# Preparing the first heads of an attention: other lags, another order of the last steps, and six projection halves done earlier

**Profiler page.** How to read it: one execution, slowest core, us unless ns; L and a number is a source line. 1 busy time by engine, 2 the same in 40 slices (tenths; PEclk the granted TensorE clock), 3 DMA queues, 4 the chain that set the end, 5 groups by cost and what they waited for, 6 DMA issues and landing times. The chain is left out here.

```text
span 763.3 us, 13907 instructions
## 1 busy us (share of the span) xinstructions
PE 679.0 (89%) x5313; PEld 529.1 (69%) x5313; DVE 501.2 (66%) x922; ACT 369.1 (48%) x695; POOL 287.3 (38%) x230
## 2 busy tenths in 40 slices
PE   4885699988999889999799898989888889999997
PEld 2774377764677656787555565589745789999986
DVE  4777557866677766778568973326943547677774
ACT  2455145655556655566555555206721534444441
POOL 1375147855586755778554643310001000000000
PEclk9996599999999999999899999979999899999999
DMA  9462822324322135322077451133400304453300
GB/s 256 114 241 67 183 53 61 70 45 103 88 66 65 43 82 123 72 57 54 21 178 193 108 156 56 3 140 113 120 1 24 100 20 143 135 145 130 115 1 27
DMA packets 49086, 71.97 MB, mean 94 GB/s; under 512 B 18414, under 2 KB 30110, under 8 KB 48894
## 3 DMA queue, kind: packets, MB, share of 16 engines
q1 hardware_dynamic: 43710, 64.81, 32.1%
q10 hardware_dynamic: 5312, 6.29, 3.2%
HBM read 40.79 MB, written 5.00 MB: 60 GB/s over the span
## 5 line engine op out<-in xcount | busy, mean ns | idle before, releaser
L536 POOL TENSOR_TENSOR probs_room<-probs_room 128x512 f32<-128x512 f32 x128 | 167.5, 1326 | 149.0 <-PE ps_o L1131 126.4
L635 ACT ACTIVATE probs_room<-ps_e 128x512 f32<-128x512 f32 x256 | 149.5, 599 | 128.1 <-PE ps_e L1111 121.9
L737 DVE TENSOR_REDUCE row_max<-ps_m 128x1 f32<-128x512 f32 (+1 forms) x256 | 169.8, 684 | 58.8 <-PE ps_m L1082 56.3
L1082 PE MATMUL ps_m<-k_stack,q_group 96*128 96x512 f32 (+1 forms) x256 | 118.3, 472 | 14.4 <-DVE row_max L737 9.4
L1111 PE MATMUL ps_e<-q_group,k_stack 99*128 99x256 f32 x512 | 111.0, 304 | 4.0 <-DVE q_group L751 1.8
L1111 PEld LDWEIGHTS ps_e<-q_group,k_stack 99*128 99x128 f32 x512 | 90.9, 197 | 27.6 <-issue 12.1
L507 POOL TENSOR_TENSOR k_rstd<-k_var,minus_half 128x16 f32<-128x16 f32 x32 | 93.8, 2931 | 2.5
L1082 PEld LDWEIGHTS ps_m<-k_stack,q_group 96*128 96x128 f32 x256 | 50.2, 200 | 43.8 <-DVE row_max L737 21.5
L1131 PE MATMUL ps_o<-probs_room,ones_hd 128*32 128x256 f32 x512 | 52.5, 399 | 0.4 <-POOL probs_room L536 0.4
L1121 PE MATMUL ps_o<-probs_room,v_new 128*32 128x256 f32 x512 | 41.5, 419 | 0.0
L971 PE MATMUL ps_kt<-w_group,ctx_T_hi 128*128 128x256 f32 x216 | 39.6, 286 | 0.0
(11 more groups left out here) (357 smaller groups left out, 1429.0 us busy)
## 6 DMA issues: line engine op xcount, KB each, us to landing
k_stack<-k_T_hi SPq DMA_DIRECT2D x128, 128.0 KB, 2.4
k_stack<-k_T_lo SPq DMA_DIRECT2D x64, 128.0 KB, 2.4
down_rows<-L_ffn_down_proj_w SPq DMA_DIRECT2D x8, 704.0 KB
v<-ctx SPq DMA_DIRECT2D x8, 512.0 KB, 5.3
gate_rows<-L_ffn_gate_proj_w SPq DMA_DIRECT2D x8, 512.0 KB, 3.9
up_rows<-L_ffn_up_proj_w SPq DMA_DIRECT2D x8, 512.0 KB, 5.3
x<-L_attn_W_in ACTq DMA_DIRECT2D x14, 256.0 KB, 3.3
w_scratch<-k_stack SPq DMA_DIRECT2D x1, 2048.0 KB, 8.9
```

Source lines behind the costliest of these rows:

```text
L536: pool.tensor_tensor(prs[:, pair % 2, :], probs(n * UN + 2 * j), probs(n * UN + 2 * j + 1), ALU.add).then_inc(s["pair_ready"], 1)
L635: act.activation(probs(i), ps_e[u % 2][:], ACT.Exp).then_inc(s["p_ready"], 1)
L737: dve.reduce_max(mx[:, t, kb:kb + 1], ps_m[u % 2][:, 0:keys_in(kb)], AX.X).then_inc(s["mx_ready"], 1)
L1082: pe.matmul(ps_m[u % 2][:, 0:m], qg[0:3 * HD, h, t * P:(t + 1) * P], kst[h % 2][0:3 * HD, kb * BK:kb * BK + m], start=True, stop=True).the ...
```

**Old kernel.**

| what | value |
|---|---|
| time, median of 3 (lowest to highest) | 762.68 us (762.41 to 764.03) |
| the profiled execution's own time | 765.06 us |
| its span in the trace | 763.3 us |
| PE busy over the span | 679.0 us (89%) |
| DVE busy | 501.2 us (66%) |
| ACT busy | 369.1 us (48%) |
| POOL busy | 287.3 us (38%) |
| granted TensorE clock, mean over the span | 0.945 of full |

**Computes.**

```python
def _ln(t, w, b):
    m = jnp.mean(t, axis=-1, keepdims=True)
    v = jnp.var(t, axis=-1, keepdims=True)
    return (t - m) * jax.lax.rsqrt(v + EPS) * w + b

def _attn(q, k, v):
    s = jnp.einsum('bhqd,bhkd->bhqk', q, k) * SCALE
    p = jax.nn.softmax(s, axis=-1)
    return jnp.einsum('bhqk,bhkd->bhqd', p, v)
...
q = _ln((x @ Wq + bq).reshape(b, s1, H, HD), qn_w, qn_b)
kv = jnp.concatenate([y_main @ Wk + bk, y_main @ Wv + bv], axis=-1)
kv = kv.reshape(b, s2, H, 2 * HD)
k = _ln(kv[..., :HD], kn_w, kn_b)
v = kv[..., HD:]
...
ctx = ctx + DCA_WEIGHT * ctx_dca
return ctx @ Wo + bo
```

**Change tried.**

- Loop of group 0: the lags from a block's second half to its steps go from 2, 3, 6, 7, 8, 9 to 1, 2, 5, 5, 5, 6 halves; DVE's order in a step is changed; the first four maxima are taken within the loop, at its last two steps.
- Tail: the steps that are left are written out one by one in a new order, on PE, DVE and ACT.
- Six halves of group 1 (`EARLY = 6`) are projected and evicted in this tail, not in units 6 to 19 of group 0's attention.
- The queries of head 0 are copied from SBUF to SBUF, not through DRAM; the steps that make the queries stand later in the loop (8 to 11, not 5 to 8).
- The DMA queue has another order: group 1's weights early; the stack of head 1 is started before head 0's last chunk.

The diff, cut to its core:

```diff
-        def kv_bank(k, first):
-            return KVB[k % 2] if first else ring[use_of[0, k] % 2]
+        def kv_bank(gp, k):
+            return KVB[k % 2] if gp == 0 or early(gp, k) else ring[use_of[0, k] % 2]
+        def early(gp, k):
+            return gp == 1 and k < EARLY
...
-        SQ, RED, NORM, TURN, HIGH, LOW = 2, 3, 6, 7, 8, 9
-        FIRST_MAX = HV - 1
+        SQ, RED, NORM, TURN, HIGH, LOW = 1, 2, 5, 5, 5, 6
+        EARLY = 6
...
+        def first_maxima(k):
+            return {HV - 2: (0, 1), HV - 1: (2, 3)}.get(k, ())
...
 (sync: the DMA queue)
+            stack_chunk(0)
+            sp.wait_ge(s["w_out"], 32)
+            load_group_weights(sp, keep, w_scr, b_scr, 1)
             sp.wait_ge(s["qTl_ready"], 1)
             for i, part in enumerate((qTh, qTh, qTl)):
+                sp.dma_start(two_part(qg[i * HD:(i + 1) * HD, 0, :]), two_part(part[0:HD, 0:LQ])).then_inc(q_in[0], 16)
+            for i, part in enumerate((qTh, qTh, qTl)):
                 sp.dma_start(q_scr[i], two_part(part)).then_inc(s["q_out"], 16)
+            stack_chunk(1)
             sp.wait_ge(s["q_out"], 48)
-            load_head_queries(sp, keep, q_scr, 0, 0)
-            for c in range(NC4):
-                sp.wait_ge(s["kthi_ready"], 2 * (c + 1))
-                stack_high(sp, 0, c)
-                sp.wait_ge(s["ktlo_ready"], 2 * (c + 1))
-                stack_low(sp, 0, c)
-                if c == 0:
-                    for h in range(1, G):
-                        load_head_queries(sp, keep, q_scr, 0, h)
+            for h in range(1, G):
+                load_head_queries(sp, keep, q_scr, 0, h)
             sp.dma_start(d_scr, keep.ctxT[:]).then_inc(keep.d_out, 16)
-            sp.wait_ge(s["w_out"], 32)
-            load_group_weights(sp, keep, w_scr, b_scr, 1)
+            stack_chunk(2)
             sp.wait_ge(s["kv_ps"], HV)
             constant_rows(1)
-            for c in range(NC4):
+            stack(sp, 1, 0)
+            stack_chunk(3)
+            for c in range(1, NC4):
                 stack(sp, 1, c)
...
 (scalar)
+            high(0, NB - 2, True)
+            values(1, 0)
+            high(0, NB - 1, True)
+            for k in range(1, EARLY):
+                values(1, k)
...
 (vector)
-            for k in range(FIRST_MAX + MXU):
-                project(0, k if k < HV else None, at(k, RED), at(k, NORM), at(k, LOW), True)
+            for k in range(HV):
+                if at(k, RED) is not None:
+                    reduce(0, at(k, RED))
+                if at(k, NORM) is not None:
+                    norm(0, at(k, NORM))
+                queries(k)
+                for m in first_maxima(k):
+                    row_max(0, m)
+                evacuate(0, k)
+                if at(k, LOW) is not None:
+                    low(0, at(k, LOW), True)
                 if k + CTX_AHEAD < CHUNKS:
                     ctx_low(k + CTX_AHEAD)
-                queries(k)
-                if 0 <= k - FIRST_MAX < MXU:
-                    row_max(0, k - FIRST_MAX)
+            norm(0, NB - 2)
+            reduce(0, NB - 1)
+            low(0, NB - 3, True)
+            row_max(0, 4)
+            row_max(0, 5)
+            low(0, NB - 2, True)
+            norm(0, NB - 1)
+            evacuate(1, 0)
+            row_max(0, 6)
+            row_max(0, 7)
+            evacuate(1, 1)
+            low(0, NB - 1, True)
+            for m in range(8, 12):
+                row_max(0, m)
+            evacuate(1, 2)
+            evacuate(1, 3)
+            row_max(0, 12)
+            row_max(0, 13)
+            evacuate(1, 4)
+            row_max(0, 14)
+            row_max(0, 15)
             minus_max(0)
             max_rows(0, 0)
+            evacuate(1, 5)
...
 (tensor)
+            project(1, 0)
+            turn(0, NB - 2, True)
+            max_unit(0, 0, 0, 4)
+            max_unit(0, 0, 0, 5)
+            project(1, 1)
+            max_unit(0, 0, 0, 6)
+            max_unit(0, 0, 0, 7)
+            turn(0, NB - 1, True)
+            for k in (2, 3):
+                project(1, k)
+                max_unit(0, 0, 0, 4 + 2 * k)
+                max_unit(0, 0, 0, 5 + 2 * k)
+            max_unit(0, 0, 0, 12)
+            max_unit(0, 0, 0, 13)
+            project(1, 4)
+            max_unit(0, 0, 0, 14)
+            max_unit(0, 0, 0, 15)
+            project(1, 5)
             pe.wait_ge(s["rows"], 5)
             turn_max(0)
             pe.wait_ge(s["kthi_ready"], NB)
             group(0, True)
```

More of the change, by code:

```diff
@@ L290, in attend, with half_at @@
         SCALE_AT = (10, 14, 22, 26, 34, 38, 42, 46)
-        def half_at(t):
-            return HALF_AT.index(t) if t in HALF_AT else None
+        def half_at(g, t):
+            return HALF_AT.index(t) if t in HALF_AT and not early(g + 1, HALF_AT.index(t)) else None
+        def first_maxima(k):
+            return {HV - 2: (0, 1), HV - 1: (2, 3)}.get(k, ())
         def block_at(t, lag):
@@ L409, in constant_rows, with stack_chunk @@
                 sp.dma_start(two_part(kst[i][3 * HD:3 * HD + 1, KEYS:]), nrow[:]).then_inc(rows_in[i], 16)
+            def stack_chunk(c):
+                sp.wait_ge(s["kthi_ready"], 2 * (c + 1))
+                stack_high(sp, 0, c)
+                sp.wait_ge(s["ktlo_ready"], 2 * (c + 1))
+                stack_low(sp, 0, c)
             def load_context(b):
@@ L494, in _ @@
                                         pattern=[[-1, HD]], channel_multiplier=1))
[L495 to L498, removed]
             def key_scale(gp, b):
@@ L522, in _ @@
                 key_scale(0, b)
+                if b < 2:
+                    part = slice(b * H, (b + 1) * H)
+                    pool.wait_ge(s["qvar_ready"], 1)
+                    pool.tensor_tensor(qrs[:, part], qv[:, part], mhalf[:], ALU.pow).then_inc(s["qpow_ready"], 1)
             for n in range(NG * G):
@@ L539, in _, with values @@
         def _(act):
-            def values(gp, hv, first):
+            def values(gp, hv):
                 act.wait_ge(s["kv_evac"], gp * HV + hv + 1)
@@ L544, in values @@
                     act.wait_ge(s["pv_ready"], (gp - 1) * G * UN)
-                src = kv_bank(hv, first)[:].rearrange("p (t h e) -> p t h e", t=2, e=2 * HD)
+                src = kv_bank(gp, hv)[:].rearrange("p (t h e) -> p t h e", t=2, e=2 * HD)
                 act.activation(values_of[gp % 2][:, 2 * hv:2 * hv + 2, :].rearrange("p t (h d) -> p t h d", d=HD), src[:, :, :, HD:], ACT.Copy).then_inc(s["v_evac"], 1)
@@ L559, in high @@
                     act.wait_ge(s["q_out"], 48)
+                    act.wait_ge(q_in[0], 48)
                 act.wait_ge(s["kt_ps"], gp * NB + b + 1)
@@ L598, in queries @@
                     act.activation(qsq, q, ACT.Square).then_inc(s["qsq_ready"], 1)
-                if k == 7:
+                if k in (9, 10):
+                    i = k - 9
                     act.wait_ge(s["par_ready"], 1)
[L601 to L605, removed]
+                    act.wait_ge(s["qT_ps"], i + 1)
+                    src = ps_m[i][:].rearrange("p (g l) -> p g l", g=2)
+                    for dst in (qT[:, 2 * i:2 * i + 2, :], qTh.rearrange("p (g l) -> p g l", g=NG)[:, 2 * i:2 * i + 2, :]):
+                        act.activation(dst, src, ACT.Identity, bias=qn[:, 1:2], scale=qn[:, 0:1]).then_inc(s["qT_ready"], 1)
             def dca_act(t):
@@ L646, in group @@
                             high(g + 1, norm_at(t, 2), False)
-                        if more and half_at(t) is not None:
-                            values(g + 1, half_at(t), False)
+                        if more and half_at(g, t) is not None:
+                            values(g + 1, half_at(g, t))
                         if more and block_at(t, 1) is not None:
@@ L670, in _ @@
             act.wait_ge(keep.kn_in, 16 * 2 * G)
-            for k in range(2 * NB + LOW):
+            for k in range(HV):
                 if k + CTX_AHEAD < CHUNKS:
@@ L674, in _ @@
                 queries(k)
-                if k < HV:
-                    values(0, k, True)
+                values(0, k)
                 if at(k, SQ) is not None:
@@ L689, in _, with evacuate @@
         def _(dve):
-            def evacuate(gp, hv, first):
+            def evacuate(gp, hv):
                 dve.wait_ge(s["kv_ps"], gp * HV + hv + 1)
-                src = kv_bank(hv, first)[:].rearrange("p (t h e) -> p t h e", t=2, e=2 * HD)
-                bias = bc((bk[:, 0:P] if first else bg[:]).rearrange("p (h d) -> p h d", d=HD), 1, 2)
-                if hv % 2 == 0 and not (first and hv // 2 < KR):
+                src = kv_bank(gp, hv)[:].rearrange("p (t h e) -> p t h e", t=2, e=2 * HD)
+                bias = bc((bg[:] if gp else bk[:, 0:P]).rearrange("p (h d) -> p h d", d=HD), 1, 2)
+                if hv % 2 == 0 and (gp or hv // 2 >= KR):
                     dve.wait_ge(s["kn_ready"], gp * NB + hv // 2 - KR + 1)
@@ L715, in low, with project @@
```

(41 more changed lines are left out.)

**Predicted.** TensorE was taken to wait for the last blocks' chain in the tail and to bound group 0's attention. Gains of 7.5 (halves), 3 (stack), 1 (tail) and 1.5 (clock) sum to 13 us: 749.5 us, range 742 to 758.

**Effect.** Run time went down by 1.3%.

The changed kernel takes 751.87 us (median of 4, 747.54 to 757.91), the kernel before 763.12 us (median of 4, 762.41 to 764.03). The ratio is 0.9872, with a 95% interval of 0.9825 to 0.992: about 10 us, 1.3% faster. Timed again beside the last experiment it was 0.9855 (0.979 to 0.9919); of the six executions then, two, the profiled one of 760.23 us among them, were over 1.5% longer than the fastest and are not in that ratio.

A forecast was written before the change was run, and what follows sets the result against it.

The forecast's parts named there:

- The halves: Group 0's attention, bound by TensorE: six halves of 1.44 us leave it, 8.6 us, counted as 7.5 us.
- the clock: From 90 to 100 us: a denser tail brings full clock back sooner, worth up to 4.5 us, counted as 1.5.
- The stack of head 1: After the first scores: begun earlier, it should remove TensorE's wait of 2.98 us, counted as 3 us.
- a tail that is through sooner: Tail: last block through about 3 us sooner, partly eaten by halves, evictions and stack DMAs; counted as 1 us.
- The other side: Tail stays at half clock, halves take 2.88 us each, first scores 12 us later; about 764.5 us; chance of slower 0.08.
- Nothing later fills the gap: The 13 us gain lies at the chain's start, ahead of three more groups, and is not lost later.

The follow-up runs named there:

- the last experiment: Kernel before with only the DMA queue order changed: group 1's weights, constant rows, head 1's first stack chunk ahead of head 0's last chunk; 761.81 us, ratio 1.0004.

**Why the prediction was right.**

The prediction of 749.5 us (742 to 758) was 13 us under the time before, the sum of four terms. The measured time is 751.87 us. The main cause of the gain is that six projection halves moved from group 0's attention, where TensorE is the bound, into the tail of the preparation, where it waited. With everything else of the change in place and the halves back in group 0's attention, the kernel took 758.87 us, a ratio of 0.997 to the kernel before, with an interval that holds 1; with the halves in the tail the ratio was 0.9872 and 0.9855.

Counted in the profiles from TensorE's first projection half to the copy of head 3's maxima (each head has such a mark, and its scores follow it), the changed kernel gained 12.9 us. Of these, 4.5 us are the moved work, 3.0 us the clock that the halves' matmuls kept up in the tail, 3.8 us the rest of the change, and 1.6 us a clock that happened to stay up behind head 2.

That 13 us predicted and 12.9 us counted agree so well is luck in part. The halves were put 3.0 us too high and the clock 1.5 us too low, and the 1.6 us belong to no term. The measured times show about 10 to 11 us. The mechanisms were the right ones but for the tail, whose first scores did not come sooner.

- **The halves: predicted 7.5, measured 4.5 us.** Six halves of 1.44 us are 8.6 us; the prediction took off 1.1 us because GpSimd comes close to bounding there, and should have taken off 4.1. The measure is a kernel that does the halves' matmuls in the tail and the halves again in group 0, against the changed kernel, both at a clock of 1.00. Three halves (4.3 us) left the stretch from head 0's mark to head 1's, and it was 3.6 us shorter. Three left the stretch from head 1's mark to head 2's, and it was only 1.4 us shorter; this second stretch in windows, for the kernel with the matmuls done twice and for the changed kernel:

```profile
106.00:132.00 26.00, 25.36 (x234) 20.01 (x234) 18.58 (x35) 16.02 (x32) 20.20 (x16) 1.00 0.30 66
```

```profile
103.00:128.00 25.00, 23.22 (x203) 16.31 (x202) 17.87 (x32) 14.85 (x29) 21.70 (x15) 1.00 0.32 72
```

TensorE's busy time falls from 25.36 of 26 us to 23.22 of 25 us, and GpSimd's rises to 21.70 of 25 us: its two kinds of work there, the sums of probabilities (about 1.3 us each) and the powers (2.91 us each), did not become less. The waits point to GpSimd too: in this stretch ScalarE waits 3.3 us for its sums, where it waited for none with the matmuls done twice. TensorE itself waits 0.6 us for GpSimd and 0.8 us for ScalarE. No run made GpSimd faster, so how much of the 4.1 us is its doing is not shown. The halves also took their evictions on VectorE and ScalarE along; no run tells these from the matmuls.

- **The clock behind head 2: not predicted, 1.6 us.** The stretch from head 2's mark to head 3's held none of the six halves, and its work on TensorE is the same (234 instructions). It took 27.8 us at a clock of 1.00 in both profiles of the changed kernel, and 29.4 us at 0.94 in the kernel with the matmuls done twice. In later stretches with the same work it goes either way (28.7 us before and 29.4 us in the changed kernel from head 6 to head 7, 29.4 and 28.8 us from head 10 to head 11), so this part is not shown to come from the change.

- **The stack of head 1: predicted 3, and 1 for a tail that is through sooner; measured 3.8 us together.** With the halves back in group 0's attention, the stretch to head 1 was 3.5 us shorter than before, without TensorE's wait of 2.98 us, and the first scores came 0.4 us sooner. The new order of the DMA queue alone, put into the kernel before, shortened the stretch to head 1 by 4.1 us and delayed the first scores by 4.6 us: a ratio of 1.0004. The row of the wait of 2.98 us names only "issue" as what ended it; that it was the stack is borne out by these two kernels, in which it is gone. Only with the new order of the preparation does the new queue come nearly free; which part of that order does it, no run tells. With the halves in the tail the first scores did not come sooner at all: 61.1 us after the first half, before and after. The last block was through 1.2 us sooner (51.8 against 53.0 us), where the prediction had 3. The loop up to the last half's eviction became 4.3 us longer (from 38.3 to 42.6 us); it holds more of VectorE's work now: four maxima (2.6 us), five low parts of keys where there were three, and one norm and one sum more (0.69 us each of these), 5.3 us in all, while VectorE's waits in it came to about 8 us before and after. The rest of the way to the mark of head 0 became 4.3 us shorter, with the early halves in it.

- **The clock: predicted 1.5 of at most 4.5, measured 3.0 us.** Without the halves in the tail the granted clock fell to 0.50 from 75 us on and was back at 1.00 only from 95 us; with their matmuls there it stayed at 1.00 and the stretch to head 1 was 3.0 us shorter. In the tail itself the clock was worth nothing between these two: the first scores came 60.7 us after the first half either way. This gain is not secure. In a second profile of the changed kernel, with the same waits, the clock was 0.66 from 75 to 80 us and 0.50 from 90 to 95 us; the first scores came 0.8 us later and the stretch to head 1 took 2.2 us longer, which gives the 3.0 us back. The Trainium skill (TensorE: Matmul & The Clock Gate, section "HAM oscillation") says that idle gaps of TensorE bring its clock down to half rate, so that the work behind a gap starts slow. The kernel before agrees, with a clock of 0.50 from 65 us on, within a gap of 4.20 us. In the changed kernel no gap in the tail was over 1.5 us; the clock was 1.00 in one profile and fell in the other, so the longest gap does not settle it here.

- **The other side**, the way in which the kernel would have become slower, was a tail at half clock with halves of 2.88 us and first scores 12 us later. In the first profile the halves took 1.43 us at a clock of 1.00. In the second it came in part: two of the halves took 2.3 and 1.8 us, and the first scores came 0.8 us later. That TensorE's work in the tail can become its bound is true, though: with 140 matmuls of 128 columns put into the tail of the kernel before, it took 773.62 us (a ratio of 1.0173), and the first scores came 16.3 us later.

- **"Nothing later fills the gap"** held for the order of the work: the stretches from head to head behind group 0 differ by at most 1.1 us. In the profiled execution 2.6 us were lost in front of the loop (last section), 2.4 us in the stretches behind head 3, with a granted clock of 0.95 against 0.98 from 370 to 440 us, and 0.6 us behind the attention, which leaves, of the 12.9 us, the 7.3 us by which its span is shorter; whether the change has a part in any of these is open.

**What to carry to other kernels.**

Work that a later stage needs anyway is the best filling for a stage in which an engine waits: it leaves the stage that this engine binds, and it can keep TensorE's clock up, which here gave 3.0 us beside 4.5 us in one profile and failed in another. Take the expected gain not as the work moved but as the distance to the next engine's bound (here 4.5 of 8.6 us, with GpSimd the next by the waits). Before a difference of two profiles is put down to moved work, see that the work was in that stretch, and compare the granted clock there. An order of transfers that removes one wait has to be tried together with what makes room for it in the queue: alone it only moved the wait from one head's keys to the other's.

**What was unexpected of the hardware.**

The time of one and the same kernel follows the mean granted clock from execution to execution. The changed kernel's four spans were 745.7, 749.2, 750.8 and 756.0 us, at 0.976, 0.970, 0.969 and 0.964. A gain of 1% needs several executions here.

Behind one and the same wait of TensorE the clock falls in one execution and stays in another. Behind the wait of 1.94 us between the marks of heads 2 and 3 it fell to about 0.50 in five of seven profiles and stayed at 1.00 in two. This costs 0.9 to 1.6 us each time: such a stretch takes 27.8 us at 1.00, 28.8 us at 0.96 and 29.4 us at 0.94.

TensorE can go at half its pace where the record says 1.00. The 16 matmuls that project the queries, ahead of all that the change touches, took 7.10 us in the profile of the kernel before and 9.35 us in that of the changed kernel, both at a granted clock of 1.00 in the windows; the first weight loads of the latter follow each other at 0.85 us, later ones at 0.43 us:

```profile
16.41 0.34 PEld L1247 LDWEIGHTS ps_m<-probs_room,attn_T 128*128 128x128 f32 x1 [0.52 <-issue]
17.26 0.34 PEld L1247 LDWEIGHTS ps_m<-probs_room,attn_T 128*128 128x128 f32 x1 [0.52 <-issue]
...
19.47 0.19 PEld L1247 LDWEIGHTS ps_m<-probs_room,attn_T 128*128 128x128 f32 x1 [0.24 <-issue]
19.90 0.19 PEld L1247 LDWEIGHTS ps_m<-probs_room,attn_T 128*128 128x128 f32 x1 [0.24 <-issue]
```

This is 2.25 of the 2.6 us by which the loop begins later. The kernel without early halves, whose program is the same up to there, took 7.11 us. The Trainium skill (TensorE: Matmul & The Clock Gate, Part 1) says that one and the same kernel runs more or fewer of its first matmuls at the low clock from run to run, and warns that the clock's records on trn2 are not always reliable. The record of 1.00 at half the pace agrees with the warning. But the slow start (8.94 to 9.35 us) was seen in all three profiles of kernels that do the halves' matmuls in the tail and in none of the four others (7.10 and 7.11 us), so it need not be chance; why is open.
